# Graph network of three hops and two attention layers: a reordered preparation, and node tables in DRAM laid out partition by partition

### Which function is being tuned?

```python
h = jnp.maximum(_layernorm(x, axis=-1), 0.0)
x = x + _L0_gnn_ref(h, L0_gnn_W, L0_gnn_b, src, dst)
h = jnp.maximum(_layernorm(x, axis=-1), 0.0)
x = x + _L1_gnn_ref(h, edge_index, ...)

# _L0_gnn_ref, three hops
out_norm = jnp.clip(out_deg, 1.0, None) ** (-0.5)     # out_deg: how often a node is in src
in_norm = jnp.clip(in_deg, 1.0, None) ** (-0.5)
for i in range(3):
    h = h * out_norm[:, None]
    h = jax.ops.segment_sum(h[src], dst, num_segments=N)
    h = h * in_norm[:, None]
    h = h @ W[i] + b[i]
    if i < 2: h = jax.nn.relu(h)

# _L1_gnn_ref: two layers of attention (gat_conv), with self loops added, relu between them
alpha = leaky_relu(a_src[src] + a_dst[dst])
e = jnp.exp(alpha - segment_max(alpha, dst)[dst])
out = segment_sum((e / segment_sum(e, dst)[dst])[:, :, None] * h[src], dst) + bias
```

### Which lines change?

- The tables lie partition by partition: node t\*128+p is in row p\*49+t. The row numbers of chunks and steps are converted on VectorE by shift, mask and multiply-add. The seven tiles of a store of width C are contiguous in a partition, in SBUF too (stride C instead of AW).
- The source indices for the histogram are loaded straight from the input as 125 partitions of 800, without a way through the padded copy. The one-hots are laid out with the chunk index last, (n, k), against iotas stored in full for 20 chunks; before, they were (k, n) with the index value broadcast along n. TensorE reads its operands with a stride of 20 elements. There are 40 blocks of 20 instead of 46 of 17.
- The counts below each tile's limit come from two comparisons on VectorE of the first and the last destination in each chunk and two matmuls, instead of 49 Sign passes. They stand after four of the 40 blocks, not after 22 of 46.
- The layernorm's statistics are made on ScalarE by 98 passes with an accumulated output (mean, then the centred square) while the histogram runs, instead of 49 `bn_stats` and 49 `bn_aggr` on VectorE after it.
- GpSimd's 14 gathers of edge rows are split into destinations (waited for before the first hop) and sources (waited for in it). The keys, start and end flags, the step's source rows and their transposes move into the steps 48 to 156 of the first hop, and their DMAs to ScalarE's queue.
- The first clear of the sums moves from GpSimd (49 copies) to VectorE (7 memsets).

```diff
-        oh_lo = ring[:, o_lo:o_hi].bitcast(BF16).rearrange("p (b k n) -> p b k n", b=2, n=P)
-        oh_hi = ring[:, o_hi:o_hi + HB * NT].bitcast(BF16).rearrange("p (b k n) -> p b k n", b=2, n=NT)
+        oh_lo = ring[:, o_lo:o_hi].bitcast(BF16).rearrange("p (b n k) -> p b n k", b=2, k=HB)
+        oh_hi = ring[:, o_hi:o_hi + HB * NT].bitcast(BF16).rearrange("p (b n k) -> p b n k", b=2, k=HB)
...
         def staged_rows(i, j, width, first=0):
-            return oh[:, bass.ds((i & 1) * TB * AW + (j * AW + first), width)]
+            stride = C if width == C else AW
+            return oh[:, bass.ds((i & 1) * TB * AW + (j * stride + first), width)]
 
         def rows_of(tab, i, width):
-            return tab.rearrange("(t p) c -> p t c", p=P)[:, bass.ds(i * TB, TB), 0:width]
+            return tab.rearrange("(p t) c -> p t c", p=P)[:, bass.ds(i * TB, TB), 0:width]
...
@@ sync @@
+            sp.wait_ge(pads_set, 1)
+            sp.dma_start(lin[0:LP, :], src.rearrange("(p f) -> p f", p=LP)).then_inc(lin_in, 16)
+            sp.wait_ge(pads_set, 3)
...
-            sp.wait_ge(edges_in, 32)
-            sp.wait_ge(pads_out, 64)
-            sp.dma_start(lin, src_pad.rearrange("a b -> (a b)").rearrange("(p f) -> p f", p=P)).then_inc(lin_in, 16)
-            sp.wait_ge(lin_in, 16)
-            sp.dma_start(dlin, dst_pad.rearrange("a b -> (a b)").rearrange("(p f) -> p f", p=P)).then_inc(lin_in, 16)
...
@@ gpsimd @@
+            link(nc.gpsimd.iota(iota_lo, pattern=[[1, P], [0, HB]], base=0, channel_multiplier=0,
+                                allow_small_or_imprecise_dtypes=True))
+            nc.gpsimd.iota(iota_hi, pattern=[[1, NT], [0, HB]], base=0, channel_multiplier=0,
+                           allow_small_or_imprecise_dtypes=True).then_inc(hist_iotas, 1)
...
             pool.wait_ge(chunks_ready, 1)
-            pool.wait_ge(lin_in, 32)
-            for b in range(SB):
-                for row, tab in ((srow, src_pad), (drow, dst_pad)):
+            pool.wait_ge(edges_in, 32)
+            pool.wait_ge(pads_out, 64)
+            for row, tab, sem_in in ((drow, dst_pad, dst_steps_in), (srow, src_pad, src_steps_in)):
+                for b in range(SB):
                     pool.indirect_dma_start(b3(row)[:, b, :], None, tab,
                                             bass.IndirectOffsetOnAxis(ap=ci[:, b:b + 1], axis=0)
-                                            ).then_inc(rows_in, 16)
-
-            def clear_first():
-                pool.wait_ge(table_stored, 16 * NI)
-                for i in range(0, NT):
-                    pool.nop(nofuse=True)
-                    nc.gpsimd.tensor_copy(acc[:, bass.ds(i * AW, AW)], zrow[:, :]).then_inc(acc_clear, 1)
+                                            ).then_inc(sem_in, 16)
...
@@ scalar @@
-            act.wait_ge(dlin_ready, 1)
+            act.wait_ge(x_in, 16 * 8)
             for t in range(NT):
-                link(nc.scalar.activation(sgn, dlin_f, ACT.Sign, scale=-1.0, bias=thr[:, t:t + 1],
-                                          accum_out=cnt[:, t:t + 1]))
-            nc.scalar.copy(t1[:, 0:1], cnt[:, 0:1]).then_inc(counts_ready, 1)
+                link(nc.scalar.activation(scrap, xa[:, t, :], ACT.Copy, scale=1.0 / C, accum_out=stat3[:, t, 0:1]))
+                link(nc.scalar.activation(scrap, xa[:, t, :], ACT.Square, scale=-1.0,
+                                          bias=stat3[:, t, 0:1], accum_out=stat3[:, t, 1:2]))
+            nc.scalar.copy(t1[:, 2:3], stat3[:, 0, 0:1]).then_inc(ln_stats, 1)
...
@@ tensor @@
-                            mm = nc.tensor.matmul(psad[:, 0:NT], oh_lo[:, b, j, :], oh_hi[:, b, j, :], start=False,
+                            mm = nc.tensor.matmul(psad[:, 0:NT], oh_lo[:, b, :, j], oh_hi[:, b, :, j], start=False,
                                                   stop=False, skip_group_check=True)
...
@@ vector @@
-                        for to, of, n in ((oh_lo, lo_b, P), (oh_hi, hi_b, NT)):
+                        for to, of, of_iota, n in ((oh_lo, lo_b, iota_lo, P), (oh_hi, hi_b, iota_hi, NT)):
                             mm = nc.vector.tensor_tensor(
                                 to[:, c, :, :],
-                                of[:, bass.ds((2 * i + c) * HB, HB)].rearrange("p (k o) -> p k o", o=1)
-                                .to_broadcast([P, HB, n]),
-                                iota_b[:, 0:n].rearrange("p (o n) -> p o n", o=1).to_broadcast([P, HB, n]),
-                                ALU.is_equal)
+                                of[:, (2 * i + c) * HB:(2 * i + c + 1) * HB].rearrange("p (o k) -> p o k", o=1)
+                                .to_broadcast([P, n, HB]), of_iota, ALU.is_equal)
...
-            hist(0, NH // 2)
+            hist(0, 2)
+            dve.wait_ge(consts, 1)
+            dve.wait_ge(dst_rows_in, 48)
+            thr_b = thr.rearrange("p (o t) -> p o t", o=1).to_broadcast([P, KB, NT])
+            for to, e in ((cmpf, 0), (cmpl, P - 1)):
+                mm = nc.vector.tensor_tensor(to.rearrange("p (b t) -> p b t", t=NT),
+                                             drow_c[:, :, e:e + 1].to_broadcast([P, KB, NT]), thr_b, ALU.is_lt)
...
+            hist(2, 3)
             dve.wait_ge(counts_sum, 1)
...
-            hist(NH // 2, NH)
+            hist(3, NH - 4)
...
-            dve.wait_ge(x_in, 16 * 8)
-            for t in range(NT):
-                link(nc.vector.bn_stats(bnst[:, 0:6], xa[:, t, :]))
-                link(nc.vector.bn_aggr(stat3[:, t, :], bnst[:, 0:6]))
...
+            dve.wait_ge(ln_stats, 1)
+            link(nc.vector.tensor_scalar(stat3[:, :, 1], stat3[:, :, 1], 1.0 / C, None, ALU.mult))
             link(row_scales(1, 1))
+            hist(NH - 4, NH)
...
+            link(nc.vector.tensor_scalar(sfr[:, 0:KB * P].bitcast(I32), csrc[:, :], 7, None, ALU.arith_shift_right))
+            link(nc.vector.tensor_scalar(csrc[:, :], csrc[:, :], P - 1, None, ALU.bitwise_and))
+            nc.vector.scalar_tensor_tensor(out=crowf, in0=csrc[:, :], scalar=float(NT), in1=sfr[:, 0:KB * P].bitcast(I32),
+                                           op0=ALU.mult, op1=ALU.add).then_inc(chunk_rowsf, 1)
...
+            dve.wait_ge(table_stored, 16 * NI)
+            for q in range(NI):
+                link(nc.vector.memset(acc[:, q * TB * AW:(q + 1) * TB * AW], 0.0))
+            nc.vector.memset(sm4[:, :], 0.0).then_inc(acc_clear, NT)
...
+            def flag_work(s):
+                if s == SROW_AT - 16:
+                    link(nc.vector.tensor_tensor(key[:, :, 1:P + 1], b3(dl), tb, ALU.add))
...
+                if s == SROW_AT - 8:
+                    dve.wait_ge(src_steps_in, 16 * SB)
+                    link(nc.vector.tensor_scalar(srow, srow, float(N - 1), None, ALU.min))
...
+                for to, first, n in ((sidx, SROW_AT + 4, SB), (endt, EROW_AT + 4, 2 * SB)):
+                    b = (s - first) // 4
+                    if 0 <= b < SB and (s - first) % 4 == 0:
+                        dve.wait_ge(rowsT_done, n + b + 1)
+                        nc.vector.tensor_copy(to[:, b * P:(b + 1) * P], pso[b % 2][:, 0:P]).then_inc(rowsT_read, 1)
```

More of the change, by code:

```diff
@@ L58 @@
 XB = 4
-HB = 17
-NH = EC // (2 * HB)
+HB = 20
+LP = 125
+LC = E // LP
+NH = LC // (2 * HB)
 DVEC = 2 * CH
 CR = 32
-assert EC % (2 * HB) == 0 and NT % TB == 0 and S % 8 == 0 and U > LAG + 1 and S >= EC + NT - 1
+assert LP * LC == E and LC % (2 * HB) == 0 and NT % TB == 0 and S % 8 == 0 and U > LAG + 1 and S >= EC + NT - 1
 def gnn(nc, x, src, dst, gw, gb, w1, as1, ad1, b1, w2, as2, ad2, b2, out):
@@ L204, in gnn @@
[L204 to L209, removed]
+        lin = ring[:, 0:LC].bitcast(I32)
+        lo_i = ring[:, LC:2 * LC].bitcast(I32)
+        hi_i = ring[:, 2 * LC:3 * LC].bitcast(I32)
+        lo_b = ring[:, 3 * LC:3 * LC + LC // 2].bitcast(BF16)
+        hi_b = ring[:, 3 * LC + LC // 2:4 * LC].bitcast(BF16)
@@ new lines, in gnn @@
+        o_lo, o_hi = 4 * LC, 4 * LC + HB * P
+        oh_lo = ring[:, o_lo:o_hi].bitcast(BF16).rearrange("p (b n k) -> p b n k", b=2, k=HB)
+        oh_hi = ring[:, o_hi:o_hi + HB * NT].bitcast(BF16).rearrange("p (b n k) -> p b n k", b=2, k=HB)
+        o_c = o_hi + HB * NT
+        iota_lo = ring[:, o_c:o_c + HB * P // 2].bitcast(BF16).rearrange("p (n k) -> p n k", k=HB)
+        o_c += HB * P // 2
+        iota_hi = ring[:, o_c:o_c + HB * NT // 2].bitcast(BF16).rearrange("p (n k) -> p n k", k=HB)
@@ new lines, in gnn @@
+        o_c += HB * NT // 2
+        zero_b = ring[:, o_c:o_c + P // 2].bitcast(BF16)
+        o_c += P // 2
+        drow_c = ring[:, o_c:o_c + KB * P].bitcast(I32).rearrange("p (b e) -> p b e", e=P)
+        o_c += KB * P
+        scrap = ring[:, o_c:o_c + C]
+        o_c += C
+        cmpf = ring[:, o_c:o_c + KB * NT]
+        cmpl = ring[:, o_c + KB * NT:o_c + 2 * KB * NT]
+        o_c += 2 * KB * NT
+        thr = ring[:, o_c:o_c + NT]
+        fl = ring[:, o_c + NT:o_c + 2 * NT]
+        ce = ring[:, o_c + 2 * NT:o_c + 3 * NT]
```

(174 more changed lines are left out.)

91 lines of the change are left out of this document (19 added, 72 removed).

### What does the profiler show before the change?

The page is one execution under the profiler, slowest core; times in us unless marked ns, Lnnn a source line. Parts: engine busy times, 40 slices in busy tenths (PEclk is TensorE's granted clock), DMA queues, the critical chain, the costliest instruction groups (busy, mean ns, idle before and its releaser), DMA issues.

```text
span 6035.5 us, 108824 instructions
## 1 busy us (share of the span) xinstructions
PE 3982.0 (66%) x15144; PEld 2613.3 (43%) x15144; DVE 3947.5 (65%) x12842; ACT 2129.2 (35%) x6879; POOL 4135.8 (69%) x4386
## 2 busy tenths in 40 slices
PE   2156666676666667666666676888777567777772
PEld 1134444454444444444444454555445445454441
DVE  7655555555555555555555676777777757777777
ACT  3100000020000002000000028888888378888883
POOL 2377777756777775677777417777777467777775
PEclk9877787787777778777777787888888878888886
DMA  1233333333333333333333424444444234444444
GB/s 57 60 96 106 106 106 106 106 91 107 106 106 106 106 106 95 106 106 106 106 106 105 122 72 112 110 111 110 109 110 113 78 107 110 110 110 110 110 109 143
DMA packets 311188, 627.31 MB, mean 104 GB/s; under 512 B 87058, under 2 KB 181726, under 8 KB 310528
## 3 DMA queue, kind: packets, MB, share of 16 engines
q0 software_dynamic: 192928, 530.18, 31.6%
q1 hardware_dynamic: 117632, 90.16, 5.0%
HBM read 573.50 MB, written 47.33 MB: 103 GB/s over the span
## 4 chain that ended last, share of the span: by engine, by line
PE 31%; DMA 19%; DVE 19%; POOL 14%; issue 12%; DVEq 3%; ACT 2%; SPq 1%; POOLq 0%
PE main L844 19%; DMA ring<-conv_tab,csrc 15%; POOL ring L589 7%; DVE acc L1152 6%; PE main L970 6%; POOL ring L599 4%; DMA ring<-attn_tab,sidx 3%; PE main L862 3%; DVEq L1152 2%; POOL oh L566 1%; DVE ring L1451 1%; PE pso L889 1%; DVE ring L1025 1%; POOL ring L624 1%; DVE ad L1345 1%
## 5 line engine op out<-in xcount | busy, mean ns | idle before, releaser
L589 POOL DMA_INDIRECT ring<-conv_tab,csrc x2346 | 2221.1, 947 | 731.0 <-issue 466.3
L1152 DVE TENSOR_TENSOR acc<-acc,main 128x257 f32 (+1 forms) x4160 | 1767.6, 425 | 1383.1 <-PE main L844 988.8
L844 PE MATMUL main<-ring,oh 128*128 x4992 | 1920.1, 544 | 1096.7 <-SPq L424 861.0
L844 PEld LDWEIGHTS main<-ring,oh 128*128 128x128 f32 x4992 | 1248.9, 271 | 1767.4 <-issue 1548.4
L599 POOL DMA_INDIRECT ring<-attn_tab,sidx x1664 | 1600.0, 962 | 526.9 <-issue 378.5
L970 PE MATMUL main<-ring,oh 128*128 128x264 f32 x3328 | 1223.2, 479 | 112.3 <-ACT ring L748 96.8
L748 ACT ACTIVATE ring<-ring 128x64 f32<-128x64 f32 x3328 | 912.9, 341 | 0.0
L1144 DVE TENSOR_SCALAR oh<-iota,dloc 128x128 f32<-128x128 f32 x2505 | 771.2, 308 | 198.8 <-issue 97.1
L662 ACT ACTIVATE nb<-acc 128x256 f32<-128x256 f32 x147 | 57.9, 404 | 2079.2 <-DVE acc L1152 1980.2
L970 PEld LDWEIGHTS main<-ring,oh 128*128 128x128 f32 x3328 | 598.3, 221 | 266.7 <-DVE ring L1451 185.0
L726 ACT ACTIVATE oh<-iota,dloc 128x128 f32<-128x128 f32 x1752 | 555.4, 392 | 18.8 <-DMA attn_tab<-oh 18.8
(11 more groups left out here) (210 smaller groups left out, 2805.2 us busy)
## 6 DMA issues: line engine op xcount, KB each, us to landing
ring<-conv_tab,csrc POOLq DMA_INDIRECT x2346, 2.8
ring<-attn_tab,sidx POOLq DMA_INDIRECT x1664
attn_tab<-oh SPq DMA_DIRECT2D x14, 910.0 KB, 4.2
conv_tab<-oh SPq DMA_DIRECT2D x14, 896.0 KB, 4.0
ring<-attn_tab SPq DMA_DIRECT2D x14, 896.0 KB, 4.9
flag_room<-start_rows SPq DMA_DIRECT2D x424, 8.0 KB
flag_room<-end_rows SPq DMA_DIRECT2D x424, 8.0 KB
conv_tab<-acc SPq DMA_DIRECT2D x7, 896.0 KB, 14.6
```

What stands on the lines that cost most here:

```text
L589: pool.indirect_dma_start(ring3[:, c % U, 0:C], None, conv_tab[k], bass.IndirectOffsetOnAxis(ap=csrc[:, c:c + 1], axis=0)).then_inc(gather ...
L844: nc.tensor.matmul(main[s % 4][:, 0:C + 1], oh[:, (s % OHR) * P:(s % OHR + 1) * P], ring[:, bass.ds(at, C + 1)], start=True, stop=True).th ...
L1152: nc.vector.tensor_tensor(a, a, main[k][:, 0:width], ALU.add).then_inc(added, 1)
```

### What were the times without the change?

| | us |
|---|---|
| median of 3 runs | 6040.2 (6039.87 to 6041.69) |
| profiled execution | 6037.3 |
| its span | 6035.5 |
| PE busy | 3982.0 (66%) |
| DVE busy | 3947.5 (65%) |
| ACT busy | 2129.2 (35%) |
| POOL busy | 4135.8 (69%) |

### What happened to the run time?

The edit saved 2.8% of the run time.

| | us |
|---|---|
| before, median | 6040.94 (6039.87 to 6041.98, 4 runs) |
| changed, median | 5874.54 (5870.05 to 5877.73, 4 runs) |
| ratio | 0.9724, interval 0.9707 to 0.9741 |
| spans of the profiled executions | 6035.5 and 5867.9 |

The account below looks back on a forecast made before the run. The prediction took the serial preparation before the first gather as what the change shortens: 163 us earlier, less 12 for flag work and clear, plus about 4 from stores, 155 saved. Forecast 5885 us, range 5858 to 5935.

Parts of the forecast that it names:

- the preparation is a serial chain, so each piece taken off it counts in full: Preparation before the first hop: serial until GpSimd's clear ends at about 313 us; first gather forecast at about 150, 163 earlier.
- a block of one-hots takes 1.9 to 2.5 us instead of 3.27: Histogram on VectorE: 3540 elements per block at a rate 1.5 to 2 times higher; 40 blocks take about 84 us.
- TensorE's strided reads are the danger: 350 ns a product would make the kernel slower: Histogram products on TensorE: strongest way to a slower kernel, 350 ns instead of 218 or less; slower by over 0.2%: 0.02.
- The 6065 us given for that case: Kernel time if each of 800 strided TensorE products took 350 ns back to back, making the histogram last 280 us.
- counts and scales cost 16 us, so ReLU starts at 113: After the histogram: 13 + 84 + 10 for counts and 6 for scales = 113; statistics, about 65 us on ScalarE, hidden.
- 8 us for the stores and 5 us of slack: Between ReLU and first gather: 24 for ReLU and 8 for stores give 145; with 5 slack, first gather about 150.
- 12 us for the flag work in the hop and for the clear: First hop: moved flag work fits mostly into VectorE's idle time; 12 us charged for it and VectorE's clear.
- shorter stores between the stages return 4 us: Stores between the stages: shorter ones return about 4 us.
- 155 us were forecast: Whole kernel: the sum of the terms is 155 us saved; faster by over 0.2% given 0.97.

### Why was the prediction right?

The main cause of the 166 us is that the serial preparation in front of the first gather became 173.1 us shorter (first gather at 141.07 us instead of 314.16), and the largest single part of it is the histogram's one-hots: with their old order put back into the changed kernel it took 5937.93 us, 63.4 us more, and with the new order alone in the kernel before the time fell by 70.0 us (in this second figure a wait of 16.50 us for gathered edge rows is included, which vanished too).

- **Step: the preparation is a serial chain, so each piece taken off it counts in full.** Right. Put back one by one into the changed kernel (5874.54 us), the old one-hots cost 63.4 us, the layernorm's statistics on VectorE 29.5 us, GpSimd's clear ahead of the gathers 19.5 us, and the flag work ahead of the hop 7.3 us. These add to 119.7 us. The rest is read from the traces and wasn't undone by itself. The histogram starts at 11.30 us instead of 33.91 (22.6 us). The last store lands 4.34 us after ReLU instead of 20.23 (15.9 us); the stores no longer stand behind the flags' DMAs in SyncE's queue, and with the old row order they landed 4.65 us after it, so it isn't the layout. VectorE's idle time of 16.50 us behind the old histogram, in which GpSimd worked off the 11 gathers left (the prediction said 13), is gone. With these three the sum is 174.7 us, 8 more than measured: 5.5 us are given back behind the first gather, and the pieces needn't add exactly. What replacing the Sign passes brought isn't separated; with the new one-hots alone in the kernel before, VectorE waited 12.2 us for them.
- **Step: a block of one-hots takes 1.9 to 2.5 us instead of 3.27.** Right: VectorE spends 1.491 + 0.664 = 2.16 us by the group means and 2.08 us by the chain, and two blocks are 4.24 us apart. The Trainium skill's page "VectorE: DVE Perf Modes", section "Mode 2×_1P", states that an operation on two tensors can make two results a cycle if they are of 16 bits, with a step of 1; the trace agrees, with 1.72 elements per ns against 0.90.
- **Step: TensorE's strided reads are the danger: 350 ns a product would make the kernel slower.** The mechanism was real, its size far smaller. (The 6065 us given for that case doesn't follow from its own terms: 280 us for the histogram instead of 84 would be 196 us on top of 5885, so 6081. And the 218 ns it starts from are the duration of one product; products overlap, and one followed the other by about 51 ns.) A product costs 81.3 us / 800 = 102 ns with operands read at a stride of 20 elements, and 40.6 / 800 = 51 ns with the old order. At 2.1 us for 20 products TensorE is now level with VectorE, which waits 0.15 to 0.2 us for it after every second or fourth block, so a still faster VectorE should bring little here (an estimate; it wasn't tried). The page "SBUF — State Buffer" of the Trainium skill (section "Door 1") says that each access that crosses to a new 16-byte line pays a penalty, and that a stride of up to 8 elements of 16 bits is free. The doubled time at a stride of 20 elements agrees with it, and so does the kernel before with the new one-hots, whose stride was 17: 82.7 us / 782 = 106 ns a product. No run here tried a stride between 1 and 17.
- **Step: counts and scales cost 16 us, so ReLU starts at 113.** Right: 111.76 us. The statistics on ScalarE were put at 65 us and took 57.7 (30.5 to 88.2). They start only when all of `x` has landed at 30.5 us, and VectorE waits 3.05 us for them; they were barely hidden.
- **Step: 8 us for the stores and 5 us of slack.** Too much: the last store lands 4.34 us after ReLU, the first gather starts 5.1 us after it, and the edge rows and transposes, done at 122 us, end long before the table. The first gather was forecast at 150 us and came at 141.07.
- **Step: 12 us for the flag work in the hop and for the clear.** The largest mis-sized term. From its first gather to the first store behind it the first hop took 999.0 us before and 1000.9 us now: 1.9 us. With the clear put back on GpSimd the first gather came 17.9 us later and the first product only 6.5 us later, but the hop ended 20.3 us later. So the hop goes in the main by its gathers, 1.25 us apart (782 x 1.25 = 978 of the 999 us), and most of VectorE's work at its start and in its steps hides under them. Not all of it does: with the flag work ahead of the hop the first gather moved by 0.5 us, the first product by 11.8 us, and the hop ended 5.0 us later. Why a late first product costs that much isn't shown.
- **Step: shorter stores between the stages return 4 us.** Wrong: nothing came back there. The lead was 171.2 us at the first store behind the first hop, 170.7 behind the second (2372.99 against 2202.30 us) and 171.4 behind the third (3456.35 against 3284.98 us). With the tables in node order again the kernel took 5871.06 us, 3.5 us less, within the spread. The projections between the stages issue their stores over 57.5 us in both kernels, so only the last store's landing can gain. Until the end of the span, in the attention layers, the lead fell to 167.6 us; these 3.8 us are less than the 7.7 us by which the four runs of the changed kernel differ, so it can't be told from their spread.

The terms that were too dear (10 of the 12 us for the hop, the 5 us of slack, and 3 of the 8 us from ReLU to the first gather) outweighed the 4 us that never came, so that 155 us were forecast and 166 us measured.

### What carries over to other kernels?

Find the chain in front of the first steady step and price its pieces one by one: here it was 5% of the span, hidden in averages of 35% to 69% busy, and every piece taken off counted nearly in full. In a loop paced by one engine, the date of that engine's first instruction counts most, and work of the others at the start costs less than its length: here a first product 11.8 us later made the hop 4.5 us longer, counted from its first gather. When one engine's operand order is changed for speed, measure what the reader of the result then pays: here the writer gained a factor of 1.9 and the reader lost a factor of 2, and they met at the same pace.

### What did the hardware show beyond expectation?

- TensorE's granted clock was 0.50 from 34 to 108 us of the changed kernel's histogram and 1.00 in the same stretch of the kernel with the statistics on VectorE. In both TensorE had been busy alike before: 5.80 and 5.83 of the 6 us from 14 to 20 us, and 3.26 and 3.23 of the 8 us from 26 to 34 us, where the clock fell in the changed kernel alone. In both 248 products recorded from 34 to 60 us filled 25 us. With the stride of 20 elements a product cost the same at either clock. ScalarE's statistics beside the histogram don't decide the clock: with them in place and only the flag work moved ahead of the hop it was 1.00 from 34 to 60 us too, with 24.91 us busy for 248 products. What decides it stays open.
- One of GpSimd's gathers was stretched to 78.97 us in the kernel before, through the whole second half of the histogram. With the old one-hots in the changed kernel, where VectorE is just as busy, most took 3.52 us, one per block; with the faster one-hots, mostly 1.5 to 1.9 us; and in the kernel before, with VectorE idle, 0.94 us. So their length goes with VectorE's operations of the histogram; why one waited through 24 blocks in the kernel before, and not in the other, stays open.
